# The third attention's reciprocal in two halves, with the expert layer's normalising between them

**Profile.** One profiled execution on the slowest core, in us unless ns is written; L12 is line 12 of the kernel. 1 busy time (PEld: TensorE's weight loads), 2 busy tenths in 40 slices (PEclk: granted clock), 3 DMA queues, 4 the chain that ended last, 5 costly groups with the idle time before them and its releaser, 6 DMA issues.

```text
span 1826.8 us, 25144 instructions
## 1 busy us (share of the span) xinstructions
PE 1644.8 (90%) x7956; PEld 1252.6 (69%) x7956; DVE 1295.0 (71%) x3066; ACT 879.1 (48%) x1662; POOL 619.8 (34%) x609
## 2 busy tenths in 40 slices
PE   6989997699999999999999988989888888887899
PEld 6979997577777777776777655666555555555565
DVE  5552446687778787877777867877557788877865
ACT  3612414565555555555555555455534444452442
POOL 2940302355554545454545432221011222210100
PEclk9989977699999999999999999999999999989999
DMA  5002001486333333333334472231001000112233
GB/s 90 1 2 25 1 1 42 119 195 148 95 97 92 98 91 97 93 92 96 93 96 116 112 190 70 71 97 39 24 12 36 24 30 24 53 39 67 86 104 93
DMA packets 131636, 134.83 MB, mean 74 GB/s; under 512 B 57106, under 2 KB 75794, under 8 KB 131506
## 3 DMA queue, kind: packets, MB, share of 16 engines
q1 hardware_dynamic: 121360, 132.29, 27.5%
q10 hardware_dynamic: 10146, 0.94, 0.5%
HBM read 127.87 MB, written 5.31 MB: 73 GB/s over the span
## 4 chain that ended last, share of the span: by engine, by line
PE 42%; DVE 18%; issue 9%; ACT 7%; SPq 2%; DMA 2%; POOL 1%; DVEq 0%; POOLq 0%; ACTq 0%
PE flow_G L100 4%; PE flow_G L102 4%; PE flow_G L101 4%; PE ypsum L1202 3%; PE flow_U L100 2%; PE flow_U L101 2%; PE flow_U L102 2%; DVE flow_phi L1555 2%; PE ypsum L100 2%; PE ypsum L101 2%; DVE flow_a L1780 2%; PE ypsum L102 2%; PE flow_U L1183 2%; DVE flow_a L1786 2%; PE ypsum L1183 1%
## 5 line engine op out<-in xcount | busy, mean ns | idle before, releaser
L1878 POOL TENSOR_TENSOR flow_alo<-flow_a,flow_ahi 128x512 fp32r<-128x512 f32 x264 | 340.6, 1291 | 334.0 <-ACT flow_ahi L1232 333.3
L100 PE MATMUL flow_G<-xn_hi,flow_hi 128*128 128x512 f32 x520 | 280.1, 539 | 35.0 <-DVE flow_a L1780 23.5
L1780 DVE TENSOR_TENSOR flow_a<-flow_G,flow_mask 128x512 f32<-128x512 f32 x256 | 175.4, 685 | 125.8 <-ACT flow_G L1399 107.2
L1399 ACT ACTIVATE flow_G<-flow_G 128x512 f32<-128x512 f32 x256 | 149.0, 582 | 156.4 <-PE flow_G L102 156.0
L1232 ACT ACTIVATE flow_ahi<-flow_a 128x512 fp32r<-128x512 f32 x264 | 165.4, 627 | 100.3 <-DVE flow_a L1786 99.4
L1786 DVE TENSOR_TENSOR flow_a<-flow_U,flow_a 128x512 f32<-128x512 f32 x296 | 204.7, 692 | 9.9
L102 PE MATMUL flow_G<-xn_hi,flow_lo 128*128 128x512 f32 x520 | 209.3, 403 | 0.0
L101 PE MATMUL flow_G<-xn_lo,flow_hi 128*128 128x512 f32 x520 | 209.2, 402 | 0.0
L100 PEld LDWEIGHTS flow_G<-xn_hi,flow_hi 128*128 128x128 f32 x520 | 100.4, 193 | 104.9 <-issue 44.1
L100 PE MATMUL flow_U<-xn_hi,flow_hi 128*128 128x512 f32 x328 | 133.9, 408 | 10.6 <-DVE flow_a L1786 7.9
L101 PE MATMUL flow_U<-xn_lo,flow_hi 128*128 128x512 f32 x328 | 131.6, 401 | 0.0
(11 more groups left out here) (559 smaller groups left out, 3917.0 us busy)
## 6 DMA issues: line engine op xcount, KB each, us to landing
flow_mask<-mask_rows_top SPq DMA_DIRECT2D x512, 128.0 KB, 3.1
flow_mask<-mask_rows_top SPq DMA_DIRECT2D x64, 256.0 KB, 3.5
flow_mask<-mask_rows_zone SPq DMA_DIRECT2D x64, 256.0 KB, 3.2
flow_step_masks<-mask_rows_steps SPq DMA_DIRECT2D x32, 256.0 KB, 3.2
x<-in_L_attn_x SPq DMA_DIRECT2D x8, 256.0 KB, 5.4
flow_raw<-in_L_ffn_expert_gate_k SPq DMA_DIRECT2D x16, 128.0 KB, 3.9
flow_raw<-in_L_ffn_expert_up_k SPq DMA_DIRECT2D x16, 128.0 KB, 3.8
flow_raw<-in_L_ffn_expert_down_k SPq DMA_DIRECT2D x16, 128.0 KB, 4.3
```

Of the source, the lines that this page charges most:

```text
L100: pe.matmul(out, w_hi, x_hi, start=start, stop=False)
L1399: act.activation(gate, gate, ACT.Silu).then_inc(ev["r_done"], 1)
L1780: dve.tensor_tensor(out, G[at % 2].psum[:, :], weight, ALU.mult).then_inc(ev["t_done"], 1)
L1878: pool.tensor_tensor(alo[i][:, :], acts[i][:, :], ahi[i][:, :].bitcast(F32), ALU.subtract)\
```

**Old kernel.**

- profiled execution: 1828.53 us
- its span: 1826.8 us
- TensorE matmul busy: 1644.8 us (90%)
- VectorE busy: 1295.0 us (71%)
- ScalarE busy: 879.1 us (48%)
- GpSimd busy: 619.8 us (34%)
- chain that ended last, by engine: TensorE 42%, VectorE 18%, issue 9%, ScalarE 7%
- the reciprocal of `quotient_1`: 8 times, 1389.5 to 1710.7 us, median 3320 ns
- TensorE waiting for the normalised tokens, 1370 to 1720 us: 27.1 us, 6 times, longest 5.1 us

**Task.**

```python
# L2_ffn, cut
h = relu(einsum('bsd,edf->bsef', x, W1) + b1)
y = einsum('bsef,efd->bsed', h, W2) + b2
out = sum over i of  w_i * y at expert (s + i - 1) % 4
# L3_attn, cut: per token, with the running num, den, m of the sequence
mo = maximum(m, kk + u)
e1, e2 = exp(m - mo), exp(kk + u - mo)
out = (e1 * num + e2 * vv) / (e1 * den + e2)
rwkv = sigmoid(receptance) * out          # then @ Wo.T
```

**Patch.** The reciprocal of `quotient_1` becomes two instructions, one for each sequence of the group; the second moves into a new step `quotient_2` together with the product that follows it. The expert layer's `normalize` moves from 7.4 to 6.6 in VectorE's order, which is behind the first half, in front of the second half and in front of the `expert` step. TensorE's `y_turn` of the third attention moves from 25.5 to 26, behind one more chunk of the expert layer.

```diff
     def place(self, kind, l, g, off):
 
         host = self.hosts[l if kind == "moe" else l - 1]
+        if (kind, l, off) == ("moe", 2, 7.4):
+            off = 6.6
+        if (kind, l, off) == ("att", 3, 25.5):
+            off = 26
...
         "dve": ((13, "peaks"), (14, "arguments"), (14.5, "receptance"), (18, "den"), (19, "num"), (21, "quotient_0"),
-                (22, "quotient_1"), (36, "choose_0"), (39.5, "choose"), (40.5, "choose_1"), (41.5, "choose_2")),
+                (22, "quotient_1"), (22.7, "quotient_2"), (36, "choose_0"), (39.5, "choose"), (40.5, "choose_1"), (41.5, "choose_2")),
...
                 def quotient_1(g):
-                    dve.reciprocal(by_batch(rneg[:, :]), o2[:, :, :]).then_inc(ev["zeros"], 1)
+                    dve.reciprocal(rneg[:, 0:SEQ], o2[:, 0, :])
+
+                def quotient_2(g):
+                    dve.reciprocal(rneg[:, SEQ:GROUP], o2[:, 1, :]).then_inc(ev["zeros"], 1)
                     dve.wait_ge(ev["zeros"], g + 2)
                     dve.wait_ge(ev["o1_done"], g + 1)
...
-                            "quotient_0": quotient_0, "quotient_1": quotient_1,
+                            "quotient_0": quotient_0, "quotient_1": quotient_1, "quotient_2": quotient_2,
```

**Forecast.** VectorE's row of work was taken to set the group's length, TensorE close behind; TensorE's gain returns as waiting and the split adds about 0.7 us over seven groups. Forecast 1827 us, 8 times in 10 between 1820 and 1837.

**Outcome.** The kernel needs nearly the same time, 0.30% more.

The kernel with the change took 1831.6 us (median of 10 runs, 1828.73 to 1835.96) beside 1825.51 us of the kernel before (10 runs, 1823.02 to 1832.16). The ratio is 1.0030 with an interval of [1.0017, 1.0042]: slower by 3 to 8 us.

A forecast was written before the change was run, and what follows sets the result against it.

The forecast's parts named there:

- VectorE sets the groups' length, so TensorE's shorter wait gains nothing: Second expert layer beside third attention: TensorE's 5.08 us wait falls about 2.9, but TensorE waits for that before the projection.
- The scale is there in time, and the split costs little: On VectorE: scale takes about 1.4 us, ready behind half of 3.32; extra reciprocal about 0.1 a group, 0.7 over seven.
- The wait moves in front of the projection, where a low clock could put it on the path: TensorE before the projection: new wait about 4 us, 2.5 lost less 1 spare, over seven groups 1836; slower 0.37.
- A gain from the first and last groups: Groups where the reciprocal or the normalising has no partner: possible gain, no size given; faster by over 0.2% 0.18.
- Where TensorE is the later of the two, a gain: Places where TensorE, not VectorE, finishes last: possible gain, no size given; faster by over 0.2% 0.18.

**Why the prediction was wrong about the likeliest case.**

The prediction gave 1827 us, no change, as the likeliest; measured were 1831.6 us beside 1825.5, a ratio of 1.0030 [1.0017, 1.0042]. The time lies inside its range of 1820 to 1837, in part by luck: the largest single loss came from a place where the prediction looked for a gain. The main cause of the loss is a standstill of VectorE that the move makes in the first group, 3.15 us in the trace; then comes TensorE's low clock in the groups behind it, 2.75 us over four groups; against them stands a gain of 1.17 us between the first two reciprocals.

**VectorE sets the groups' length, so TensorE's shorter wait gains nothing: right.** TensorE's wait for the normalised tokens fell from 5.08 to 2.01 us (2.2 was forecast), but a wait in front of the projection appeared, and over all groups the two together stayed, 27.1 us before and 26.7 after. With the first group's normalising at its old place and the second half of the reciprocal replaced by a fill, TensorE's first wait was the same and the kernel 12.5 us faster than with both halves. Part of that was the clock; where the granted clock was the same in both, 0.79, a group took 40.55 us against 41.93, near the 1.48 us that VectorE was spared. What VectorE is spared counts, what TensorE is spared in that wait does not.

**The scale is there in time, and the split costs little: right.** The normalising starts right behind the first half. From the start of the reciprocal to the product behind it, less the normalising's 0.93 us in between, VectorE needs 3.42 us (1471.26 to 1475.61) against 3.35 before (1470.37 to 1473.72), so 0.07 us a group where 0.1 was forecast. With the split alone, everything else at its old place, the ratio was 0.9992 [0.9980, 1.0004].

**The wait moves in front of the projection, where a low clock could put it on the path: right in kind, taken for the less likely case.** The prediction named this as the strongest way to slower, with 1.5 us for each of seven groups. The new waits were 2.6 to 3.8 us, and the granted clock in the 8 us from the projection's start, 1.00 before, fell to between 0.63 and 0.82. Of the four groups that all took 41.7 us before, two paid, 1.39 and 1.17 us; the other two paid 0.22 and nothing. That it is the clock is shown: with the first group's normalising at its old place and ten products that nothing reads put into that wait, the granted clock was 1.00 there, all four groups took 41.68 to 41.71 us as before the change, and the kernel went from a ratio of 1.0013 to 0.9983. So the step was overpriced in size, about 2.8 us over the four groups instead of 1.5 each, and underpriced in chance: all five of the new waits left a granted clock of 0.82 or less. The Trainium skill, page "TensorE: Matmul & The Clock Gate", Part 1, says that the gate which follows the array's activity has only two settings, 1.2 GHz for an idle array and 2.4 GHz for a busy one; the trace agrees, with products of 512 columns starting 0.43 us apart behind the wait and 0.23 us apart later in the same group. A granted clock of 0.79 is thus a mean over a stretch at the low level and one at the full.

**A gain from the first and last groups: the first group held the largest loss instead. This is the step that failed.** The prediction saw that the first group has no reciprocal to be split and took that for a chance of gain. It did not look at what else VectorE does there. The normalising moved in front of the expert step and also in front of the last division of the second attention, which shares that place only in this one group. The tile in the one buffer for normalised tokens had not been turned by TensorE yet, so VectorE stood still for 4.99 us with the division behind it, and TensorE waited 6.04 instead of 3.20 us for that division. The stretch between the third expert layer's sums of the first and the second group grew from 50.19 to 53.34 us. With that one move alone put into the kernel before, it grew to 53.32; with it alone taken out of the change, it was 50.18 again and the ratio fell from 1.0030 [1.0017, 1.0042] to 1.0013 [1.0000, 1.0027]. Those two intervals overlap; the stretch is what shows it, and of the six profiles without the move five have 50.18 to 50.20 us there and one 51.23. The Trainium skill, page "PSUM — Partial Sum Buffer", section "Engine vs sequencer instructions", says that VectorE's queue is strictly first in, first out; the trace agrees: the expert step and the division do not pass the waiting normalising, though in the kernel before both began ahead of the turning that it waited for (1341.62 and 1342.29 against 1342.68 us).

**Where TensorE is the later of the two, a gain: right.** In the first attention group TensorE had been waiting 1.70 us for the normalised tokens and waits no more; the distance between the first two reciprocals fell from 39.13 to 37.96 us. With the second half of the reciprocal replaced by a fill it was 37.94, so VectorE's reciprocal does not set the length there. Which of the two moves, of the normalising or of TensorE's `y_turn`, brings this gain was not tried.

The distance between the seventh and eighth reciprocal, in the last expert layer, was 1.56 us shorter in the profiled execution of the change. That is chance and no gain: it goes with the clock that TensorE was granted behind a wait of 3.25 us that all eight profiles have. At a granted clock of 1.00 the eighth reciprocal came 27.19 us behind that wait (after the change), at 0.79 28.75 us (before it), at 0.63 29.94 and 29.96 (two of the experiments).

What stays open: why waits of the same length leave different clocks, and what the move of `y_turn` does by itself. With the added products it was in place and the groups took 41.7 us as before, so at the full clock it costs them nothing that the trace shows.

**What to carry to other kernels.**

Before moving a step up in an engine's order, list every step that it passes in every group, the first and the last ones too, and what the moved step itself may still have to wait for; on an engine that keeps its order, a wait for a buffer is paid by all that stands behind. Where another engine sets the length of the loop, a shortened wait of TensorE comes back in front of the next thing it is owed, so ask where it lands: behind it TensorE may run at half its clock, and it matters whether that slow stretch lies in the other engine's shadow (the old place here) or on the path (the new one). If the wait can't be removed, products that nothing reads, as many as fit into it, can be worth more than the idle time. And before a stretch of a single profile is put down to a change, compare the granted clock in it: here the clock behind one unchanged wait alone moved a distance by up to 2.8 us from one profile to the next.

**What the runs showed of the hardware that was not expected.**

- Waits of the same length left different clocks. After three waits of 3.80 to 3.82 us in front of the projection the granted clock over the next 8 us was 0.63, 0.82 and 0.66, and after two of 2.60 us it was 0.79 in both. The effect on the group went from nothing to 1.4 us. After a wait of 3.25 us in the last expert layer, the same in eight profiles, it was 1.00 twice, 0.79 to 0.82 four times and 0.63 twice.
- The clock also fell behind the shorter first wait, but not each time: behind 2.01 us of waiting the turning still took 0.66 us, near the 0.64 of the full clock, and then products of 512 columns followed 0.43 us apart. Over the 8 us from the turning the granted clock was 0.79 in two of the five groups and 1.00 in three, after waits of 1.98 to 2.05 us. In those two TensorE came later to the projection and waited 2.60 us there; in the other three it waited 3.80 to 3.82.
- Ten products that nothing reads, 2.9 us of them in each of five groups, made the kernel faster, from a ratio of 1.0013 [1.0000, 1.0027] to 0.9983 [0.9969, 0.9997]; the projection behind them ran at the full clock.
- The same instructions ahead of the changed stretch took different times in different executions: the first group's sum came at 1332.47, 1329.99, 1328.19, 1328.11, 1330.75, 1326.78, 1330.34 and 1327.09 us in the eight profiles (before, after, and the six experiments), though no kernel differs ahead of it. Spans of single executions can't settle a difference of 3 us here; distances between marks behind that point can, where the granted clock between them is read too.
